# The mixer's five engine programs, written out for sixteen steps in place of loops

**Trace summary.** How to read it: one execution, slowest core, us unless ns; L and a number is a source line. 1 busy time by engine, 2 the same in 40 slices (tenths; PEclk the granted TensorE clock), 3 DMA queues, 4 the chain that set the end, 5 groups by cost and what they waited for, 6 DMA issues and landing times. The chain is left out here.

```text
span 1185.9 us, 39530 instructions
## 1 busy us (share of the span) xinstructions
PE 1023.3 (86%) x12967; PEld 853.7 (72%) x12967; DVE 887.0 (75%) x2181; ACT 711.9 (60%) x1446; POOL 582.3 (49%) x630
## 2 busy tenths in 40 slices
PE   4799999999986888788788762399999999999995
PEld 3477777787773446667666651399999999999995
DVE  4677777777764338787787784299999999999995
ACT  1276665666542346766667641377777777777773
POOL 0426656565666414556555565044444444544544
PEclk9899999999997778999999995699999999999998
DMA  8010000000103001121121125622222221222110
GB/s 315 20 46 30 30 29 30 29 29 29 39 3 108 1 18 55 44 66 52 61 68 50 61 74 104 100 58 54 55 61 59 59 54 50 64 60 53 45 25 1
DMA packets 72368, 64.90 MB, mean 55 GB/s; under 512 B 9812, under 2 KB 58227, under 8 KB 72237
## 3 DMA queue, kind: packets, MB, share of 16 engines
q1 hardware_dynamic: 57132, 43.46, 13.1%
q0 software_dynamic: 10016, 17.16, 4.7%
q10 hardware_dynamic: 5090, 2.32, 1.3%
HBM read 33.44 MB, written 24.72 MB: 49 GB/s over the span
## 5 line engine op out<-in xcount | busy, mean ns | idle before, releaser
L1318 POOL DMA_INDIRECT out<-e_y,e_xg x184 | 183.8, 999 | 78.2 <-issue 78.0
L1366 PE MATMUL e_ps<-e_xt,w_hl 128*128 128x256 f16 x736 | 201.4, 274 | 1.4 <-DVE e_xt L1457 1.3
L1367 PE MATMUL e_ps<-e_xt,w_hl 128*128 128x256 f16 x736 | 201.3, 274 | 0.0
L1368 PE MATMUL e_ps<-e_xt,w_hl 128*128 128x256 f16 x736 | 201.2, 273 | 0.0
L810 POOL DMA_INDIRECT rows<-m_rows,m_place x128 | 127.1, 993 | 44.2 <-issue 44.2
L251 POOL TENSOR_SCALAR vm<-v,early 128x512 f32<-128x512 f32 x96 | 148.7, 1566 | 0.0
L1383 PE MATMUL e_ps<-w_hl,e_hid_hl 128*128 x736 | 144.1, 220 | 0.0
L1382 PE MATMUL e_ps<-w_hl,e_hid_hl 128*128 x736 | 143.7, 219 | 0.0
L1384 PE MATMUL e_ps<-w_hl,e_hid_hl 128*128 x736 | 143.7, 219 | 0.0
L1449 DVE SCALAR_TENSOR_TENSOR e_hid_hl<-e_hid,e_hid_hl 128x512 f16<-128x512 f32 x184 | 127.5, 693 | 20.1 <-ACT e_hid_hl L1422 19.9
L1443 DVE SCALAR_TENSOR_TENSOR e_hid<-e_ps,e_act 128x512 f32<-128x512 f32 x184 | 126.0, 685 | 3.3 <-PE e_ps L1368 3.2
(11 more groups left out here) (248 smaller groups left out, 2595.8 us busy)
## 6 DMA issues: line engine op xcount, KB each, us to landing
e_xg<-rows SPq DMA_DIRECT2D x92, 133.0 KB
resid<-in_x SPq DMA_DIRECT2D x8, 1024.0 KB, 14.7
xb<-in_x SPq DMA_DIRECT2D x32, 256.0 KB, 2.6
m_rows<-resid SPq DMA_DIRECT2D x32, 256.0 KB, 2.7
out<-e_y,e_xg POOLq DMA_INDIRECT x184, 2.3
m_w_f<-in_L_ffn_gate_up_proj SPq DMA_DIRECT2D x1, 2048.0 KB, 8.6
rows<-m_rows,m_place POOLq DMA_INDIRECT x128
rows<-nobody SPq DMA_DIRECT2D x15, 133.0 KB, 7.8
```

The costliest lines, as they stand in the source:

```text
L1318: nc.gpsimd.indirect_dma_start(out_rows, bass.IndirectOffsetOnAxis(ap=who, axis=0), y[:, slot, i, :], None, bounds_check=B * TOK - 1, oob_ ...
L1366: t.matmul(o, hi, x2[0], start=True, stop=False)
L1367: t.matmul(o, hi, x2[1], start=False, stop=False)
L1368: last = t.matmul(o, lo, x2[0], start=False, stop=True)
```

**Old kernel.**

| what | us |
|---|---|
| median of 3 runs | 1189.16 (1189.03 to 1190.62) |
| the profiled execution, its own time | 1187.7 |
| its span | 1185.9 |
| DVE, PE, ACT, POOL busy over the span | 887.0, 1023.3, 711.9, 582.3 |
| mean granted clock of PE, as a share of 2.4 GHz | 0.943 |

**Computes.**

```python
def _L1_attn_ref(x, Wq, bq, Wk, bk, Wv, bv):
    q = (x @ Wq + bq).reshape(B, L, H, D)
    k = (x @ Wk + bk).reshape(B, L, H, D)
    v = (x @ Wv + bv).reshape(B, L, H, D)
    Q = _feature_map(q)          # elu + 1
    K = _feature_map(k)
    KV = jnp.einsum('nshd,nshv->nhdv', K, v_scaled)
    Z = 1.0 / (jnp.einsum('nlhd,nhd->nlh', Q, K.sum(axis=1)) + EPS)
    out = jnp.einsum('nlhd,nhdv,nlh->nlhv', Q, KV, Z) * S
...
    logits = x @ router_w + router_b
    top_w, sel = jax.lax.top_k(logits, TOP_K)
...
t = t + _L1_attn_ref(_ln_t(t), ...)
t = t + _L1_ffn_ref(_ln_t(t), ...)
```

**Modification.**

`pipelined` gets an argument `written_out`. When it is true, all steps are written out with integers and there is no loop. The five calls in `token_mixer` (SP, POOL, ACT, PE, DVE) pass it. The calls in `agent_attention` don't.

```diff
-def pipelined(eng, steps, depth, unroll, work):
+def pipelined(eng, steps, depth, unroll, work, written_out=False):
...
+    if written_out:
+        for m in range(steps + depth - 1):
+            body(m, m)
+        return
     for m in range(depth):
         body(m, m)
     with eng.Fori(0, (steps - depth) // unroll) as turn:
...
-            pipelined(sp, PAIRS, 2, 2, [(0, residuals)])
+            pipelined(sp, PAIRS, 2, 2, [(0, residuals)], written_out=True)
...
             pipelined(pe, PAIRS, 4, 2, [
...
-            ])
+            ], written_out=True)
```

**After the run.** Run time went down by 0.91%.

| | before | after |
|---|---|---|
| median of 5 runs | 1189.16 us | 1180.06 us |
| lowest to highest | 1188.43 to 1192.67 | 1174.38 to 1182.12 |
| profiled execution, its time / its span | 1187.7 / 1185.9 us | 1180.06 / 1178.2 us |
| instructions in the profile | 39530 | 38413 |

The kernel takes 0.9909 of its old time (95% interval 0.9891 to 0.9927): it is 9.1 us faster. Forecast were 1181.4 us, 7.8 us less than the median before, in a range from 1177.8 to 1186.0. From profile to profile the gain is 7.6 us in the time and 7.7 in the span.

A forecast was written before the change was run, and what follows sets the result against it. The prediction took each mixer step as one closed chain: DVE's program with its small gaps, and two round trips to PE. Savings of 0.65 us a step, 7.8 us for 12 steps, gave 1181.4 us, range 1177.8 to 1186.0.

The forecast's parts named there:

- The step: An undisturbed mixer step falls by 0.65 us, from 17.86 to 17.2 us; for 12 steps 7.8 us.
- the two additions: DVE's addition of `mixed`, L1142 to L1144: 0.83 us in the loop, 0.73 written out; saves 0.20 us a step.
- the two round trips: DVE's idle time before L1139, waiting on PE's `outs`: 1.36 us falls to 1.29, twice a step; saves 0.14 us.
- `route` at nothing: DVE's L1154 to L1168: register work runs during the tensor instructions, 2.92 us in the loop, 2.96 written out; saves 0.
- the rule on the DRAIN: Skill's rule that a semaphore costs nothing extra; cited for the rival that register work is hidden, about 1188.7 us, chance 0.05.
- The branch: The branch at the end of a loop turn costs at most 0.11 us, 0.05 us a step.
- the skill's rule: A taken branch outside the two loaded pages fetches by DMA; at 2.7 us a turn, another 16 us gain.
- Code loads: Some 30 more loads in the mixer, cost taken as 0; rival that they stall DVE, up to 1203 us, chance 0.06.
- The slack of POOL and PE: In the mixer step POOL's wait shrinks from 4.4 to about 3.8 us, PE's from 1.2 to 0.6 or more.
- PE's clock: Half-clock excess in the loop stays 2.4 us; rivals: costs more, 1184.9 us, chance 0.14; no longer falls, 1179.0 us, chance 0.13.
- The end of the mixer and the experts: The mixer's end, 58.85 us, moves forward whole, the experts the same distance behind; 1.5 us allowed both ways for PE's clock.
- the 1.46 us: The median of the runs lies 1.46 us above the profiled execution, assumed to do so again.

The follow-up runs named there:

- E1: Only DVE's mixer program written out, the other engines keep their loops, against the kernel before: 1180.6 us, ratio 0.9934.
- E2: Only PE's mixer program written out, the other engines keep their loops, against the kernel before: 1188.62 us, ratio 0.9990.
- E3: DVE's and PE's mixer programs written out, SP, POOL and ACT keep their loops, against the kernel before: 1180.8 us, ratio 0.9925.
- E5: The kernel before with DVE's mixer loop as three turns of four steps in place of six of two: 1200.48 us, ratio 1.0067.

**Why the prediction was right.**

**The step.** Foretold were 0.65 us less, 17.2 us. Measured are 17.19, 0.67 us less. The mechanism held too, interval by interval (means of steps 8 and 9, before less after): the two additions give 0.22 us for a forecast of 0.20, L1097 to L1051 0.17 for 0.16, L1182 to L1184 0.10 for 0.10, the two round trips 0.15 for 0.14. Each gap was read from a place in the same trace where the same instructions had constants already, so no price had to be guessed. The engines' shares hold less exactly: 0.50 us in E1 and 0.12 in E2 look like the terms 0.51 and 0.14, but each contains a change of the delay by POOL's scatters, which the forecast didn't have.

**`route` at nothing.** Right: 2.92 before, 2.95 after. The register instructions behind its tensor instructions ran in their shadow. But this says nothing about semaphores, which are there in both kernels, and so the prediction's remark that `route` agrees with the rule on the DRAIN isn't borne out. By that rule, from "VectorE: DVE Perf Modes" of the Trainium skill, a semaphore costs nothing extra. The trace disagrees for these short instructions: in E3 above, L1059, which waits for nothing, starts 0.08 us after L1058, and L1060, which waits with a constant count, starts 0.20 us after L1059. Where the count or the address comes from a register as well and the wait stands in front of it, 0.10 us comes on top, as at L1148.

**The branch.** This term was mis-read. I took the difference of two neighbours, 17.91 and 17.80, as the branch, 0.05 us a step. In the trace before, the interval with the branch in it, L1122 to L1131, takes 0.67 us, start to start (588.29 to 588.96), for 0.61 without it (570.44 to 571.05): 0.06 a turn, 0.03 a step. The rest of the difference comes from L1055, which takes 0.29 us in the longer step and 0.18 in the other, by POOL's scatter. The change saves 0.03 us a step there too, so this term came out by luck. The sentence that the trace disagrees with the skill's rule was too broad. The trace showed only that this body did not meet the rule's condition, code outside the loaded pages, and E5 shows a pause of the kind that the rule describes.

**Code loads.** Nothing for DVE was right. The number was too high: 19 more loads in the mixer, not 30.

**The slack of POOL and PE.** This step failed for POOL, without a cost. I wrote that POOL's wait shrinks to 3.8 us and PE's to 0.6 or more. They are 4.3 and 1.2, so PE's is within its bound. Their own programs got shorter as well: POOL's idle spell with issue as the cause ahead of its first scatter of a step went from 0.52 to 0.17 us, and another of 0.36, in every second step, is gone. I had counted that work as worth nothing for the step, which was right, and then forgotten it in the slack, which was not.

**PE's clock.** I kept the half-clock excess at 2.4 us and gave the case that it goes a chance of 0.13. It fell to 1.0, all of it in step 4, so that rival was the nearer one. It is worth 1.4 us here. The loop as a whole gained 9.4 us, 1.6 more than the 7.8 foretold, and in the profile 1.6 us were given back behind the loop. That the two cancel, and the total lies so close to the forecast, is luck.

**The end of the mixer and the experts.** "It moves forward whole" was off by 0.9 us, and the experts by 0.7. Both are inside the 1.5 us allowed. The profiled execution, 1180.06 us, agrees to 0.2 us with its forecast of 1179.9. The median is 1.3 us below the forecast because the 1.46 us by which I put it above the profiled execution did not come again: here the profiled execution is the median. How far the other stages scatter is seen over the profiles: step 4 starts between 478.0 and 484.6 us where the attention stage is unchanged, and the mixer's end takes 61.1 to 63.2.

**What to carry to other kernels.**

Look in the trace for a place where the loop's instructions stand outside the loop (a prologue, an epilogue) and lay the two stretches beside each other. The difference, start to start, is the price of computed counts and addresses, and only that part counts which lies on the engine whose program closes the chain. Write out that engine and those it makes round trips with, one at a time, since the others may bring nothing or take some back. Before a difference of 0.1 us between two steps is given a cause, lay them beside each other instruction by instruction: here most of it was another engine's scatter, not the branch. Count the instructions of a loop's body before it is made longer: the two-step body stayed loaded and the four-step body didn't, and that costs more than all the register work.

**What the runs showed that was not expected.**

- A back branch on DVE costs 0.06 us with a body of 212 instructions and comes with 2.5 to 2.6 us of idle time with 418. Two jumps back in place of five made the kernel 0.7% slower.
- A short DVE instruction that begins 0.57 to 0.75 us after a scatter of POOL ends 0.93 us after the scatter's start, 74 times of 74, and takes up to 0.36 us for 0.16. With SP, POOL and ACT written out beside DVE and PE it takes 0.20, and a step 17.19 us for 17.12.
- PE's half-clock steps among steps 5 to 15 were in all five profiles that keep DVE's loop and in none of the nine without it, one of which has steps as long as those of E2.
- PE's straight-line code in the attention stage still stalled for up to 1.3 us at a time, while in the experts' stage 46 loads cost it next to nothing.
